# A scan kernel on eight cores: one more state scaled by ScalarE, the split of B on TensorE, whole-width softplus sum and dt*x on GpSimd

## The diff under test

State 19 goes to ScalarE, so 21 of 32 states are flipped and VectorE multiplies 11; the sets are spread anew. B is split into bf16 parts by TensorE: a product with minus the identity takes the part off what stands in PSUM, and ScalarE copies the last part out. GpSimd's softplus sum and dt*x run over both halves in one instruction each. Several slots move.

```diff
-ACT_U = [2, 5, 8, 9, 12, 13, 16, 17, 18, 21, 24, 25, 28, 29, 31]
-POOL_U = [3, 11, 15, 20, 30]
+ACT_U = [3, 5, 7, 9, 12, 13, 16, 17, 18, 19, 22, 24, 27, 29, 30, 31]
+POOL_U = [4, 10, 15, 20, 28]
-CENTER, VAR, FLIP_Y, OUT = 28, 29, (5, 8), (11, 11, 15)
+CENTER, VAR, FLIP_Y, OUT = 27, 31, (6, 8), (11, 11, 14)
-FLIP_B, COPY_B = 19, 20
-XPROJ, DT_AT = (14, 14), ((21,), (22,))
+FLIP_B, COPY_B = 19, 19
+XPROJ, DT_AT = (12, 14), ((21,), (22,))
-COPY_X, COPY_Z, SILU, RESIDUAL = (4, 9), 10, 11, 16
+COPY_X, COPY_Z, SILU, RESIDUAL = (4, 9), 11, 11, 14
-SPLIT_HI, SPLIT_REST, SPLIT_MID, SPLIT_LO, STORE_C, MOVE_PARTS = 13, 16, 16, 17, 17, 22
-SPLUS_IN, SOFTPLUS, SUM_DT, DT_X = (21, 23), 24, (23, 24), (24, 25)
-FLIP_DTX, COPY_DTX = (27, 29), (26, 28)
+SPLIT_HI, SPLIT_REST, SPLIT_MID, REST_MID, SPLIT_LO, STORE_C, MOVE_PARTS = 14, 16, 15, 18, 18, 18, 23
+SPLUS_IN, SOFTPLUS, SUM_DT, DT_X = (21, 21), 23, 23, 24
+FLIP_DTX, COPY_DTX = (27, 29), (26, 30)
...
-        def softplus_sum(engine, b, c, half):
+        def softplus_sum(engine, b, c):
             engine.wait_ge(ln_done, chunk(b, c + 1))
-            engine.tensor_tensor(dt[:, (c + 1) % 2, half], xz[:, 0, half], xz[:, 1, half],
-                               ALU.add).then_inc(dt_done, 1)
-        def dt_times_x(engine, b, c, half):
-            engine.wait_ge(dt_done, chunk(b, c + 1, NH) - (NH - 1 - half))
+            engine.tensor_tensor(dt[:, (c + 1) % 2], xz[:, 0], xz[:, 1], ALU.add).then_inc(dt_done, NH)
+        def dt_times_x(engine, b, c):
+            engine.wait_ge(dt_done, chunk(b, c + 1, NH))
             engine.wait_ge(silu_done, chunk(b, c + 1))
-            at = (c + 1) % 2
-            engine.tensor_tensor(dtx[:, at, half], dt[:, at, half], xc[:, half], ALU.mult).then_inc(dtx_done, 1)
+            engine.tensor_tensor(dtx[:, (c + 1) % 2], dt[:, (c + 1) % 2], xc[:, :], ALU.mult).then_inc(dtx_done, NH)
...
+            def split_lo(b, c):
+                act.wait_ge(rest_mid_done, chunk(b, c + 1))
+                act.activation(parts[:, 2, :], proj_ps[0:S, :], ACT.Copy).then_inc(proj_emptied, 1)
...
+            def take_off(b, c, part):
+                done, off = (hi_done, rest_done) if part == 0 else (mid_done, rest_mid_done)
...
+                pe.wait_ge(done, chunk(b, c + 1))
+                pe.matmul(proj_ps[0:S, :], minus[:, :], parts[:, part, :], start=False, stop=True,
+                          skip_group_check=True).then_inc(off, 1)
...
-            def split_rest(b, c):
-                dve.wait_ge(hi_done, chunk(b, c + 1))
-                dve.tensor_tensor(proj_ps[0:S, :], proj_ps[0:S, :], parts[:, 0, :], ALU.subtract).then_inc(rest_done, 1)
-            def split_lo(b, c):
-                dve.wait_ge(mid_done, chunk(b, c + 1))
-                dve.tensor_tensor(parts[:, 2, :], proj_ps[0:S, :], parts[:, 1, :], ALU.subtract).then_inc(proj_emptied, 1)
```

More of the change, by code:

```diff
@@ L57 @@
 LOG_EXP, SILU_SET = "natural_log_exp_and_others", "silu_and_others"
-CENTER, VAR, FLIP_Y, OUT = 28, 29, (5, 8), (11, 11, 15)
+CENTER, VAR, FLIP_Y, OUT = 27, 31, (6, 8), (11, 11, 14)
 COPY_Y = (7, 10)
-X_AT, Z_AT = ((1, 2, 2, 3), (6, 6, 8, 8)), ((10,), (11,))
-FLIP_B, COPY_B = 19, 20
-XPROJ, DT_AT = (14, 14), ((21,), (22,))
-CENTERED, RSTD, SCALE, LAYER_NORM = 28, 29, 29, 0
-COPY_X, COPY_Z, SILU, RESIDUAL = (4, 9), 10, 11, 16
+X_AT, Z_AT = ((1, 2, 2, 3), (6, 6, 8, 8)), ((9,), (11,))
+FLIP_B, COPY_B = 19, 19
+XPROJ, DT_AT = (12, 14), ((21,), (22,))
+CENTERED, RSTD, SCALE, LAYER_NORM = 27, 31, 29, 0
+COPY_X, COPY_Z, SILU, RESIDUAL = (4, 9), 11, 11, 14
 FIRST_CENTER, FIRST_VAR, FIRST_X_AT = 0, 2, ((6, 6, 6, 7), (7, 8, 8, 8))
@@ L72 @@
 GATE, STORE_X2, OUT_SCALES = 3, RESIDUAL + 1, RESIDUAL + 1
-SPLIT_HI, SPLIT_REST, SPLIT_MID, SPLIT_LO, STORE_C, MOVE_PARTS = 13, 16, 16, 17, 17, 22
-SPLUS_IN, SOFTPLUS, SUM_DT, DT_X = (21, 23), 24, (23, 24), (24, 25)
-FLIP_DTX, COPY_DTX = (27, 29), (26, 28)
-PLACES = ((18, 19, 20, 21, 22), (23, 25, 25, 26, 27), (29, 30, 30, 33, 33))
+SPLIT_HI, SPLIT_REST, SPLIT_MID, REST_MID, SPLIT_LO, STORE_C, MOVE_PARTS = 14, 16, 15, 18, 18, 18, 23
+SPLUS_IN, SOFTPLUS, SUM_DT, DT_X = (21, 21), 23, 23, 24
+FLIP_DTX, COPY_DTX = (27, 29), (26, 30)
+PLACES = ((17, 18, 19, 20, 21), (23, 25, 25, 26, 27), (29, 30, 30, 32, 34))
 CONV_AT = {}
@@ L90 @@
 assert T == 2 * SPREAD ** 2
-DIL_SLOTS, ADD_DILATED, DILATED_OUT, STORE_ROWS = (6, 7, 11, 13, 14), ((19, 19), (22, 24)), (21, 24), 25
+DIL_SLOTS, ADD_DILATED, DILATED_OUT, STORE_ROWS = (6, 8, 9, 13, 14), ((19, 19), (24, 25)), (22, 25), 26
 PAD_PARTS = 4
-PADDED_AT = [[c * S + s for s in (3, 5, 8, 12)] for c in (1, 4)]
-EDGES_AT = ((1, 13), (4, 13))
+PADDED_AT = [[c * S + s for s in (4, 6, 12, 14)] for c in (1, 4)]
+EDGES_AT = ((1, 15), (4, 15))
 LOAD_Z = [(0, 19), (0, 23), (0, 27), (0, 31)]
-RAW_SUMS = [(0, 20), (0, 24), (0, 28), (0, 30), (1, 2), (1, 6), (1, 12), (1, 20)]
+RAW_SUMS = [(0, 19), (0, 25), (0, 28), (0, 30), (1, 1), (1, 5), (1, 9), (1, 21)]
 RAW_SQUARES = [(c, s + 1) for c, s in RAW_SUMS]
-X2_SQUARE, BAND_SQUARES = RESIDUAL + 2, (22, 30)
+X2_SQUARE, BAND_SQUARES = RESIDUAL + 2, (25, 29)
 Z1_SQUARES = [CONV_AT[0, k][-1] + 2 for k in range(NC)]
@@ L249, in build @@
         a_neg = sb("a_neg", [P, NH * S])
+        minus = sb("minus", [S, S], BF16)
         gamma = sb("gamma", [P, 1])
@@ L371, in build @@
         mid_done = sem("part_mid")
+        rest_mid_done = sem("rest_of_mid_in_psum")
         parts_in = sem("parts_moved")
@@ L895, in _ @@
                             scale_tokens(pool, *state_at(at + S)[:2])
[L896 to L902, removed]
+                        if s == SUM_DT:
+                            softplus_sum(pool, b, c)
+                        if s == DT_X:
+                            if (b, c) != (0, 0):
+                                pool.wait_ge(side_emptied, read(b, "out", c))
+                            dt_times_x(pool, b, c)
         @block.scalar
@@ L919, in prepare_selectors @@
                     made = act.activation(select[block, :], ident[block, block], ACT.Copy)
-                made.then_inc(setup_a, 1)
+                act.activation(minus[:, :], ident[0:S, 0:S], ACT.Copy, scale=-1.0).then_inc(setup_a, 1)
             def group_deviation(b, name):
@@ L1238, in prepare_chunk @@
                     split_mid(b, c)
+                if s == SPLIT_LO:
+                    split_lo(b, c)
                 if s == COPY_B:
@@ L1328, in _ @@
             copy_b(0, -1)
+            split_lo(0, -1)
             softplus_in(0, -1, 0)
@@ L1538, in x_proj @@
                     mm.then_inc(proj_filled, 1)
+            def take_off(b, c, part):
+                done, off = (hi_done, rest_done) if part == 0 else (mid_done, rest_mid_done)
+                if (b, c, part) == (0, -1, 0):
+                    pe.wait_ge(setup_a, 2)
+                pe.wait_ge(done, chunk(b, c + 1))
+                pe.matmul(proj_ps[0:S, :], minus[:, :], parts[:, part, :], start=False, stop=True,
+                          skip_group_check=True).then_inc(off, 1)
             def dt_proj(b, c, half):
@@ L1706, in _ @@
                     extra(0, part, use)
+                if use[0] == "xproj":
+                    take_off(0, -1, 0)
+                if use[0] == "flip_b":
+                    take_off(0, -1, 1)
             for b in range(B):
@@ L1716, in _ @@
                             extra(image, part, use)
+                        if s in (SPLIT_REST, REST_MID) and (b, c) != (B - 1, NC - 1):
+                            take_off(b, c, (SPLIT_REST, REST_MID).index(s))
             for at in range(N_STATES - LAG, N_STATES):
@@ L1913, in _ @@
             convolution_weights()
[L1914 to L1919, removed]
+            softplus_sum(dve, 0, -1)
+            dt_times_x(dve, 0, -1)
             start_ahead(dve, u_made)
@@ L1934, in _ @@
                         scan(b, c, s, 1)
[L1936 to L1939, removed]
                         if b + 1 < B and BAND_CHUNK <= c < BAND_CHUNK + BANDS and s in DIL_SLOTS[1:]:
```

## What the kernel has to compute

```python
x_dbl = jnp.einsum('bld,ed->ble', xc, x_proj_w)
dt, Bc, Cc = jnp.split(x_dbl, [DT_RANK, DT_RANK + D_STATE], axis=-1)
dt = jax.nn.softplus(jnp.einsum('blr,dr->bld', dt, dt_proj_w) + dt_proj_b)
A = -jnp.exp(A_log)
def step(h, inputs):
    dt_t, x_t, B_t, C_t = inputs
    h = h * jnp.exp(dt_t[..., None] * A) + (dt_t * x_t)[..., None] * B_t[:, None, :]
    y = jnp.einsum('bds,bs->bd', h, C_t)
    return (h, y)
```

## Baseline

| | before |
|---|---|
| measured | 1768.1 us median of 3 (1754.38, 1768.1, 1817.93) |
| profiled execution | 1750.86 us, span of the slowest core 1748.9 us |
| TensorE products / weight loads | busy 81% / 60% of the span |
| VectorE | busy 88%, 1537.6 us |
| ScalarE | busy 84%, 1462.4 us; scaling one quarter of a u (L1119) 495 ns, 960 times |
| GpSimd | busy 85%, 1479.9 us |
| TensorE flip into u (L1485) | 287 ns, 2560 times; 8 per flipped state |
| TensorE broadcast of B (L1672) | 395 ns, 192 times |

### One profiled run, no edit

The page is one execution under the profiler, slowest core; times in us unless marked ns, Lnnn a source line. Parts: engine busy times, 40 slices in busy tenths (PEclk is TensorE's granted clock), DMA queues, the critical chain, the costliest instruction groups (busy, mean ns, idle before and its releaser), DMA issues. The chain is left out here.

```text
span 1748.9 us, 26285 instructions; the slowest of 8 cores (1740.5 to 1748.9 us)
## 1 busy us (share of the span) xinstructions
PE 1421.2 (81%) x8576; PEld 1046.2 (60%) x8576; DVE 1537.6 (88%) x1387; ACT 1462.4 (84%) x2789; POOL 1479.9 (85%) x902
## 2 busy tenths in 40 slices
PE   2797878888787878868797888999888989867686
PEld 1466666666565656647676656666665756656432
DVE  7498999999999999969998999999999999999311
ACT  4699998898988888959888998999999898978250
POOL 0099999999999999889999989999999999999300
PEclk9898989999999999989898999999999999999688
DMA  4444332333323333653335332423223333333501
GB/s 116 106 115 105 94 102 85 98 98 93 97 88 105 91 97 99 107 90 100 93 93 132 106 106 90 115 91 103 83 96 104 91 101 93 100 91 107 128 19 66
DMA packets 134404, 170.25 MB, mean 97 GB/s; under 512 B 48246, under 2 KB 64892, under 8 KB 134268
## 3 DMA queue, kind: packets, MB, share of 16 engines
q1 hardware_dynamic: 133244, 167.12, 34.6%
q10 hardware_dynamic: 1024, 1.44, 0.3%
HBM read 148.85 MB, written 14.94 MB: 94 GB/s over the span
## 5 line engine op out<-in xcount | busy, mean ns | idle before, releaser
L887 POOL TENSOR_TENSOR hc<-h,c_sb 128x1024 f32<-128x1024 f32 x512 | 1209.9, 2376 | 51.7 <-issue 26.5
L1818 DVE TENSOR_TENSOR_SCAN h<-decay,carry,u_ps 128x512 f32<-128x512 f32 x896 | 1075.0, 1259 | 50.9 <-PE u_ps L1485 34.3
L1131 ACT ACTIVATE decay<-dt,a_neg 128x512 f32<-128x512 f32 x1024 | 671.3, 711 | 30.0 <-DVE h L1818 23.9
L1485 PE MATMUL y_ps<-ident,hc 128*128 128x128 f32 x4096 | 551.3, 279 | 18.2 <-POOL hc L887 18.2
L1485 PEld LDWEIGHTS y_ps<-ident,hc 128*128 128x128 f32 x4096 | 486.1, 145 | 41.5 <-POOL hc L887 22.3
L1485 PE MATMUL u_ps<-ident,u_t 128*128 128x128 f32 x2560 | 380.5, 287 | 106.7 <-DVE h L1818 71.1
L1485 PEld LDWEIGHTS u_ps<-ident,u_t 128*128 128x128 f32 x2560 | 307.6, 148 | 227.2 <-DVE h L1818 94.7
L1119 ACT ACTIVATE u_t<-dtx_t,b_t 128x256 f32<-128x256 f32 x960 | 406.7, 495 | 11.6 <-PE u_ps L1485 10.7
L1801 DVE TENSOR_TENSOR u_ps<-dtx,u_ps 128x1024 f32<-128x1024 f32 x192 | 232.5, 1211 | 11.4 <-PE u_ps L1672 10.1
L867 POOL TENSOR_TENSOR u_t<-dtx_t,b_t 128x1024 f32<-128x1024 f32 x80 | 152.6, 1907 | 80.9 <-ACTq L1106 80.9
L1818 DVE TENSOR_TENSOR_SCAN h<-decay,u_ps 128x512 f32<-128x512 f32 x128 | 146.1, 1198 | 10.5 <-PE u_ps L1485 7.7
(11 more groups left out here) (217 smaller groups left out, 1244.9 us busy)
## 6 DMA issues: line engine op xcount, KB each, us to landing
c_sb<-bc_dram SPq DMA_DIRECT2D x512, 256.0 KB, 3.2
x_dram<-x SPq DMA_DIRECT2D x16, 256.0 KB, 3.9
padded<-x SPq DMA_DIRECT2D x12, 256.0 KB, 5.1
edge<-padded SPq DMA_DIRECT2D x96, 32.0 KB
x_dram<-decay SPq DMA_DIRECT2D x4, 512.0 KB, 4.2
bc_dram<-cen SPq DMA_DIRECT2D x16, 128.0 KB, 3.8
x_dram<-z SPq DMA_DIRECT2D x4, 512.0 KB, 4.8
z<-x_dram SPq DMA_DIRECT2D x4, 512.0 KB, 7.2
```

Source lines behind the costliest of these rows:

```text
L887: pool.tensor_tensor(hc[:, at % HC_RING], h[:, at % H_RING], c_sb[:, at % C_RING:at % C_RING + 1, :].broadcast_to([P, NH, T]), ALU.mult).t ...
L1131: act.activation(decay[:, index(b, c, s) % DECAY_RING, half], dt[:, c % 2, half], ACT.Exp, scale=a_neg[:, at:at + 1]).then_inc(a_made, 1)
L1485: return pe.matmul(dst, src, ident[:, :], is_transpose=True, skip_group_check=True, **flags)
L1818: dve.tensor_tensor_scan(h[:, at % H_RING, place], decay[:, at % DECAY_RING, place], u_ps[:, u_slot(at, place)], start, ALU.mult, ALU.add) ...
```

## Expected

VectorE, GpSimd and ScalarE were taken as nearly full, with GpSimd's floor about 93.4 us per chunk and ScalarE fullest in the second image. Of VectorE's 38 us some 18 remained: from around 1,760 to 1,742 us, range 1,712 to 1,772.

## On the chip

New time over old: 1.0088, so slower.

The changed kernel is slower: ratio 1.0088 of the kernel before, 95% interval 1.0063 to 1.0114 (medians 1780.58 and 1764.13 us of 18 runs each). On another chip it came out at 1.0072 (1.0059 to 1.0085), with medians of 1765.24 and 1754.37 us. Runs in which the cores of a die were slowed down by a lower clock are left out of these ratios, so they are not quotients of the two medians.

A forecast was written before the change was run, and what follows sets the result against it.

The forecast's parts named there:

- the sentence on the merging in the sum: GpSimd, scan stage: merging two 1.28 us halves saves some 0.17 us, twice; floor falls from 93.8 to about 93.4 us per chunk.
- VectorE's relief: VectorE, scan stage: state 19's product and two subtractions leave, 2.5 us per chunk, 38 us over 15 chunks if all counted.
- VectorE's saving is partly turned into waits: Scan stage: waits for GpSimd and ScalarE leave about 1.6 us per chunk in the first image, 0.8 in the second.
- another way to the slow side: Scan stage: ScalarE and TensorE deliver late in runs of five flipped states, about 2 us per chunk, 1,790 us; no separate chance.
- the fullest engine: ScalarE, second image: four scalings and a small copy more take it from 91.6 to about 94.1 us per chunk.

## Afterwards

### Why the prediction was wrong

The prediction was 1,742 us, faster by about 1%, with a range of 1,712 to 1,772; measured was a median of 1780.6 us, slower by 0.9%. On a second chip the changed kernel took 1765.2 us, inside the range, but there too it was slower than the kernel before, by 0.7%. The direction was wrong on both.

**The main cause: the merged dt*x.** The prediction booked GpSimd's merging of two halves into one instruction as a saving of 0.17 us, for the sum and for dt*x alike, and didn't ask who waits for the first half. TensorE turns over the first half of dt*x at slot 27, before a flip of the scan's input. With one whole-width product it gets that half 1.1 us later (2.43 instead of 1.34 us after the product's start), and what stands behind it in program order comes later too. The changed kernel with dt*x alone in halves took 0.9984 of the time before (0.9972 to 0.9995), the changed kernel on the same chip 1.0072 (1.0059 to 1.0085): this one instruction costs 0.9%, some 15 us, or about 1.0 us in each of 15 chunks with GpSimd's saving already taken off. The kernel before with only the sum and product merged (their second halves issued one slot earlier) came to 1.0182. The Trainium skill, page "PSUM — Partial Sum Buffer", section "Engine vs sequencer instructions", says that matrix products start and complete in program order, even though a weight load may overlap products in flight. The traces agree: the product for the centring, behind the held flip, moved with it by 1.1 us. The step that failed is the sentence on the merging in the sum: it has the price of an instruction, and puts at nothing the time by which its first result comes later.

**VectorE's relief was overvalued.** "VectorE's saving is partly turned into waits" was the right idea, with the wrong size: 18 us were to be left of 38. Without the merged dt*x the change brings 0.16%, about 3 us. In the kernel before, taking the two subtractions away and giving them to nobody brought 6.5 of 20 us. What the relief can bring is seen at GpSimd, in a stretch where TensorE had nearly its full clock (kernel before, core 0, 1050 to 1250 us; busy us of TensorE, its weight loads, VectorE, ScalarE and GpSimd, then clock and DMA):

```profile
1050.00:1250.00 200.00, 181.40 (x1121) 130.93 (x1120) 190.72 (x166) 183.60 (x354) 194.26 (x123) 0.99 0.38 98
```

```profile
L887 POOL TENSOR_TENSOR hc<-h,c_sb 128x1024 f32<-128x1024 f32 x67 | 158.3, 2375 | 4.0 <-issue 2.9 <-DVE h L1818 1.0
...
L885 POOL COPY carry<-h 128x4 f32<-128x4 f32 x34 | 6.6, 194 | 1.8 <-DVE h L1818 1.8
```

GpSimd is busy for 194.3 of 200 us and waits for 5.8, of which 2.8 are for VectorE's scans, 1.3 us per chunk. The other 2.9 us are "issue", in which it waited for nothing that the profile shows; nothing here says that a faster VectorE would shorten them.

The same book can be kept for each kernel. GpSimd's work is nearly the same in all, so by as much as a kernel is slower GpSimd must wait longer; the columns tell for whom. They are sums of its waits from 250 to 1650 us, means of the eight cores of the profiled executions, in us (the first row is from the first chip, the others are from the second):

| kernel | span of a core | GpSimd's waits | for VectorE's scans | for the inverse deviation |
|---|---|---|---|---|
| before | 1745.3 | 65.6 | 23.9 | 0 |
| changed | 1756.8 | 77.4 | 29.4 | 15.6 |
| changed, dt*x in halves | 1744.5 | 65.6 | 28.3 | 4.6 |
| before, sum and dt*x merged | 1778.6 | 95.1 | 54.0 | 0 |
| before, no subtractions | 1738.9 | 58.9 | 15.6 | 0 |

The merged dt*x costs the changed kernel 11.8 us of waiting, of which 11.0 stand at the end of the chain of the norm. The subtractions, left out, took 8.3 us off the waits for scans, and others grew a little. The relief in the changed kernel took nothing off these waits.

**The rest of the relief became waits for TensorE.** On core 0, between 250 and 1650 us, VectorE waited for TensorE for 42.5 us before and for 73.2 after, while its work fell by about 35. The prediction had named another way to the slow side: decay factors and flips that come late in runs of flipped states, for 2 us per chunk. That is not what happened. VectorE's waits for decay factors went from 6.1 to 6.6 us, those for flips from 33.9 to 38.3, those for the broadcast of B from 8.6 to 34.9. With dt*x in halves VectorE still waited for TensorE for 68.3 us, so most of this isn't the work of the merging. ScalarE, which the sum made the fullest engine, didn't delay the decay factors; it is waited for in the norm and in the split. With the old sets of states and the new slots, TensorE had 8 flips less per chunk and the kernel took 1.033. With the norm's old slots and the new sets it took 1.031: the waits for the broadcast fell to 15.3 us, and those for flips rose to 99.1. Both of these parts belong together, and undoing either alone does not take the slowdown back.

**The split on TensorE** was counted as a saving for VectorE of 1.3 us per chunk at no price. Putting it back on VectorE changed the ratio to 1.0059 (1.0040 to 1.0078), no clear difference from the changed kernel's 1.0072 and 1.0088. TensorE's wait for ScalarE's copies at the flip of B, 14.3 us on core 0, went with it, which fits a trade of one for the other; the two were not measured on one chip.

**What stays open.** State 19 alone, without its sets and slots, was not tried, nor were the other moved slots one by one. The merging costs twice as much in the kernel before as in the changed one. The table shows where it arrives: there as waits for the scans, 54.0 us against 23.9, and in the changed kernel at the end of the norm, 15.6 us against 4.6. Why TensorE is held for 32.2 us there and for 17.1 in the changed kernel is not shown (the second sum and the second half of dt*x also moved to an earlier slot). The changed kernel was 0.16 points slower against the kernel before on the first chip than on the second; the intervals overlap, and the first chip's low-clock stretches (granted clock 0.80 on core 6 for 140 us) may be part of it.

### What to carry to other kernels

Before two instructions are merged, ask who waits for the first of them: a saving of 0.2 us per merged instruction made the first result 1.1 us later and the kernel 1.0 us per chunk slower, because an engine that works in program order stood waiting for half of the result. Where several engines are above 90% busy, look how long the next one waits for it before counting on a saving: GpSimd waited 23.9 us for VectorE's scans here, and 20 us of work taken off VectorE brought 6.5. Sets and slots in such a schedule are judged together: the old sets alone, or the old norm slots alone, cost about 2.5% against the changed kernel.

### What the runs showed of the hardware

GpSimd's product of two f32 operands took 1.28 us at 512 elements per partition and 2.36 at 1024. Joining two halves saved 0.2 us.

TensorE's granted clock can fall without any added work: with the sum and product merged on the kernel before, TensorE's wait for dt*x grew from 5.6 to 32.2 us, and the cores' mean granted clock went from about 0.946 to between 0.925 and 0.931. How much of the 1.8% is the clock was not separated. Nor does the clock simply follow TensorE's waits. With the old sets of states, and 8 flips less per chunk, it was 0.915 to 0.923; with the norm's old slots, where TensorE waited the longest of all these kernels, it was 0.933 to 0.942, much as in the changed kernel (0.935 to 0.946).

A low clock can hit two cores of a die and spare the other two: between 1015 and 1155 us of the changed kernel's first profiled execution cores 6 and 7 were granted 0.80, cores 4 and 5 0.99. VectorE got through 116 us of work in that stretch on core 6 and through 128 us on core 4.
